# Windowed attention with q/k norm: uniform rotated loop, normalisation ahead of the turns, feature-major output

## The diff under test

The loop of every engine becomes one loop over i from -3 to 33 without a prologue of its own. The turns of the probabilities, and their copies, come in the iteration after their exps. The exps also write their sums (`accum_out`); VectorE takes the reciprocals and multiplies `prob` by them before it is turned. The values product has V as its stationary operand and gives the output feature-major, so that the four turns of `osb` go. One logarithm and one exp serve the roots of q and k together, and so does one `floor`.

```diff
                     def p0_turn(u):
-                        after(pe, "exp0", u)
+                        after(pe, "norm0", u)
...
                     def p1_turn(u):
-                        after(pe, "exp1", u)
+                        after(pe, "norm1", u)
...
-                        after(pe, "res", u - 1)
-                        for q in range(2):
-                            for s in range(4):
-                                for blk in range(2):
-                                    r = blk * BQ
+                        after(pe, "oT", u - 1)
+                        for s in range(4):
+                            for blk in range(2):
+                                for q in range(2):
+                                    r, z = blk * BQ, q * HD
                                     v = V if blk else VA
-                                    last = nc.tensor.matmul(psPO[r:r + BQ, 1 + q, s * (HD + 1):(s + 1) * (HD + 1)],
-                                                            probT[:, q, s, r:r + BQ], v[:, u % VRING, 2 * s + q, :],
-                                                            start=True, stop=True, tile_position=(0, r))
+                                    last = nc.tensor.matmul(psP[z:z + HD, 1, s * P + r:s * P + r + BQ], v[:, u % VRING, 2 * s + q, 0:HD],
+                                                            probT[:, q, s, r:r + BQ], start=True, stop=True, tile_position=(0, z))
                         last.then_inc(W["values"], 1)
-
-                    def o_turn(u):
-                        after(pe, "osb", u)
-                        for c in range(4):
-                            last = nc.tensor.transpose(psP[:, 1, c * P:(c + 1) * P],
-                                                       osb[:, 2 * c:2 * c + 2, :].rearrange("p h d -> p (h d)"), idt[:])
-                        last.then_inc(W["o_turn"], 1)
...
TensorE's loop (the prologue of 14 calls is gone):
+                    for i in turns:
+                        if inside(i + 2):
                             k_mm(i + 2)
+                        if inside(i):
                             k_turn(i)
+                        if inside(i - 1):
+                            p0_turn(i - 1)
+                            p1_turn(i - 1)
+                        if inside(i):
+                            scores(i)
+                        if inside(i - 1):
+                            values(i - 1)
                         if inside(i + 3):
                             h_turn(i + 3)
+                        if inside(i + 2):
+                            v_mm(i + 2)
+                        if inside(i + 3):
+                            q_mm(i + 3)
...
                             y_mm(i - 1)
...
                             q_turn(i + 1)
-                        if inside(i):
-                            p0_turn(i)
-                            p1_turn(i)
ScalarE:
-                    def log(u, a, x):
...
-                    def rnorm(u, a, x):
...
+                    def log(u):
+                        after(act, "ssm", u)
+                        nc.scalar.activation(lns[:], ss[:], ACT.Ln, scale=65536.0).then_inc(W["ln"], 1)
+
+                    def rnorm(u):
+                        after(act, "ln", u)
+                        after(act, "q_done", u - 1)
+                        after(act, "k_norm", u - 1)
+                        nc.scalar.activation(rn[:], lns[:], ACT.Exp, scale=-0.5, bias=rnbias[:]).then_inc(W["rn"], 1)
...
                             last = nc.scalar.activation(prob[:, q, s, :], psS[:, q, s * P:(s + 1) * P], ACT.Exp,
-                                                        bias=negmax[:, q, s:s + 1])
+                                                        bias=negmax[:, q, s:s + 1], accum_out=rec2[:, q, s:s + 1])
...
+                    for i in turns:
                         if inside(i):
                             qT_copy(i)
                         if inside(i + 2):
                             squares(i + 2, 0, "q")
+                            squares(i + 2, 1, "k")
+                        if inside(i - 1):
+                            pT_copy(i - 1, 0)
+                            pT_copy(i - 1, 1)
                         if inside(i + 1):
                             v_copy(i + 1)
                         if inside(i + 2):
+                            log(i + 2)
+                            rnorm(i + 2)
+                        if inside(i):
+                            exps(i, 0)
                         if inside(i + 3):
                             h_copy(i + 3)
                         if inside(i - 1):
                             oT_copy(i - 1)
                         if inside(i):
                             exps(i, 1)
VectorE (reciprocals and the old normalise are gone):
+                    def floor(u):
+                        after(dve, "q_ss", u)
+                        after(dve, "k_ss", u)
+                        nc.vector.tensor_scalar(ss[:], ss[:], 1e-24, None, ALU.max).then_inc(W["ssm"], 1)
+
+                    def normalise(u, q):
+                        after(dve, f"exp{q}", u)
+                        nc.vector.reciprocal(rec2[:, q], rec2[:, q]).then_inc(W[f"rec{q}"], 1)
+                        after(dve, f"rec{q}", u)
+                        nc.vector.tensor_tensor(prob[:, q], prob[:, q], rec2[:, q].unsqueeze(2).to_broadcast([P, 4, P]),
+                                                ALU.mult).then_inc(W[f"norm{q}"], 1)
...
+                        if inside(i - 2):
+                            residual(i - 2)
                         if inside(i + 2):
                             rotary(i + 2, 1, t2, "q_sin", "q_sum")
+                        if inside(i - 1):
+                            normalise(i - 1, 1)
+                        if inside(i + 2):
+                            sums(i + 2, 0, "q")
                         if inside(i):
                             kT_copy(i)
                         if inside(i + 2):
                             sums(i + 2, 1, "k")
+                            floor(i + 2)
+                            after(dve, "q_sq", i + 2)
+                            rotary(i + 2, 0, t1, "q_cos", "q_done")
                         if inside(i):
                             neg_max(i, 0)
                             neg_max(i, 1)
                         if inside(i + 2):
                             k_norm(i + 2)
+                        if inside(i + 3):
+                            h_copy(i + 3)
...
+                        if inside(i):
+                            normalise(i, 0)
GpSimd:
-                    for u in range(2, NT):
+                    for u in range(NT):
                         q_sum(u)
+                        q_scale(u)
                         k_rotary(u)
-                        q_scale(u)
                         k_sum(u)
```

More of the change, by code:

```diff
@@ L260, in bass_macaron @@
             "h_turn", "q_mm", "k_mm", "v_mm", "q_turn", "k_turn", "scores", "p0_turn", "p1_turn", "values", "o_turn", "y_mm",
-            "h_act", "h_dve", "q_sq", "k_sq", "q_ln", "k_ln", "q_rn", "k_rn", "qT", "kT", "exp0", "exp1", "pT0", "pT1",
-            "v", "oT", "q_cos", "q_sin", "q_ss", "k_ss", "q_ssm", "k_ssm", "k_norm", "max0", "max1", "rec", "osb", "res",
-            "q_sum", "q_done", "k_rot", "k_done", "va", "vw0", "vw1")}
+            "h_act", "h_dve", "q_sq", "k_sq", "qT", "kT", "exp0", "exp1", "pT0", "pT1",
+            "v", "oT", "q_cos", "q_sin", "q_ss", "k_ss", "k_norm", "max0", "max1", "rec", "osb", "res",
+            "norm0", "norm1", "rec0", "rec1", "ln", "rn", "ssm", "q_sum", "q_done", "k_rot", "k_done", "va", "vw0", "vw1")}
         n_w = {k: 0 for k in W}
@@ L285, in windowed_attention @@
             for name in W:
-                n_w[name] += NT
+                n_w[name] += 0 if name in ("osb", "o_turn", "rec") else NT
+            turns = range(-3, NT + 2)
             def inside(u):
@@ L389, in values @@
                         pe.wait_ge(W["va"], landed(u))
-                        after(pe, "res", u - 1)
-                        for q in range(2):
-                            for s in range(4):
-                                for blk in range(2):
-                                    r = blk * BQ
+                        after(pe, "oT", u - 1)
[3 more added lines that the diff above has]
+                                    r, z = blk * BQ, q * HD
                                     v = V if blk else VA
-                                    last = nc.tensor.matmul(psPO[r:r + BQ, 1 + q, s * (HD + 1):(s + 1) * (HD + 1)],
-                                                            probT[:, q, s, r:r + BQ], v[:, u % VRING, 2 * s + q, :],
-                                                            start=True, stop=True, tile_position=(0, r))
+                                    last = nc.tensor.matmul(psP[z:z + HD, 1, s * P + r:s * P + r + BQ], v[:, u % VRING, 2 * s + q, 0:HD],
```

(120 more changed lines are left out.)

3 lines of the change are left out of this document (removed).

## The computation

```python
h = shift_token(x)                       # second half of the features from the token before
q, k, v = split(h @ wqkv)                # 8 heads of 64
q = l2norm(q) * qs
k = l2norm(k) * ksc
q, k = rotary_xpos(q, k)
# windows of 64 queries, each sees its own and the previous 64 keys
sim = einsum('bhwid,bhwjd->bhwij', bq, bk)
sim = where(mask, -max, sim)
attn = softmax(sim, axis=-1)
out = einsum('bhwij,bhwjd->bhwid', attn, bv)
x = x + o @ wo
```

## The kernel as it stood

| | |
|---|---|
| median of three runs | 2705.54 us |
| profiled execution | 2711.12 us |
| its span in the profile | 2709.3 us |
| TensorE busy | 2250.0 us (83%) |
| VectorE busy | 1905.4 us (70%) |
| ScalarE busy | 1485.6 us (55%) |
| GpSimd busy | 1291.6 us (48%) |

### Profiler output for the unedited kernel

The page is one execution under the profiler, slowest core; times in us unless marked ns, Lnnn a source line. Parts: engine busy times, 40 slices in busy tenths (PEclk is TensorE's granted clock), DMA queues, the critical chain, the costliest instruction groups (busy, mean ns, idle before and its releaser), DMA issues. The chain is left out here.

```text
span 2709.3 us, 76988 instructions
## 1 busy us (share of the span) xinstructions
PE 2250.0 (83%) x28564; PEld 1627.0 (60%) x28564; DVE 1905.4 (70%) x4815; ACT 1485.6 (55%) x4197; POOL 1291.6 (48%) x1360
## 2 busy tenths in 40 slices
PE   2999988999779999999899978999792471997084
PEld 1777675777666777776577766777681251654042
DVE  5777666777655677676777755777676762997982
ACT  2788745888556566665688844888652012333011
POOL 1777515777363333332677713777550272112056
PEclk9999989999899999999999989999996595998577
DMA  2111111111212222221111110111104022001012
GB/s 82 33 38 38 33 40 24 38 38 39 62 44 62 59 57 58 57 60 46 33 38 38 37 47 16 37 38 37 26 1 122 13 40 42 2 2 46 17 29 34
DMA packets 119039, 108.41 MB, mean 40 GB/s; under 512 B 39568, under 2 KB 96912, under 8 KB 117904
## 3 DMA queue, kind: packets, MB, share of 16 engines
q1 hardware_dynamic: 107408, 95.10, 13.8%
q0 software_dynamic: 11264, 8.40, 2.4%
HBM read 27.01 MB, written 12.58 MB: 15 GB/s over the span
## 5 line engine op out<-in xcount | busy, mean ns | idle before, releaser
L726 POOL TENSOR_TENSOR t<-qn,comb 128x512 f32<-128x512 f32 x256 | 322.1, 1282 | 130.8 <-DVE qn L633 130.8
L712 POOL TENSOR_TENSOR t<-t 128x256 f32<-128x256 f32 x256 | 180.9, 729 | 266.7 <-DVE t L582 266.7
L1095 POOL TENSOR_TENSOR qk<-t 128x512 f32<-128x512 f32 x128 | 161.2, 1284 | 298.7 <-issue 278.8
L510 ACT ACTIVATE prob<-psS,negmax 128x128 f32<-128x128 f32 x1024 | 279.4, 392 | 5.3 <-DVE negmax L627 5.3
L591 DVE COPY kRs<-psS 128x512 f32<-128x512 f32 x128 | 88.5, 691 | 213.9 <-PE psS L346 213.9
L1007 DVE TENSOR_TENSOR t<-psF,VA 128x1024 f32<-128x1024 f32 x128 | 155.7, 1218 | 80.6 <-PE psF L839 76.5
L517 ACT COPY probT<-psPO 128x512 f32<-128x512 f32 x256 | 149.0, 583 | 67.3 <-PE psPO L375 66.2
L712 POOL TENSOR_TENSOR qk<-t 128x256 f32<-128x256 f32 x256 | 183.4, 742 | 0.3
L582 DVE TENSOR_TENSOR t<-psF,comb 128x512 f32<-128x512 f32 x256 | 173.7, 678 | 6.9 <-ACT sq L470 5.0
L599 DVE TENSOR_REDUCE ss<-sq 128x8 f32<-128x512 f32 x256 | 172.7, 675 | 7.0 <-ACT sq L470 7.0
L627 DVE TENSOR_REDUCE negmax<-psS 128x4 f32<-128x512 f32 x256 | 164.5, 684 | 10.7 <-PE psS L365 8.8
(11 more groups left out here) (348 smaller groups left out, 6394.2 us busy)
## 6 DMA issues: line engine op xcount, KB each, us to landing
VA<-V SPq DMA_DIRECT2D x256, 130.0 KB, 2.4
VW<-V SPq DMA_DIRECT2D x256, 65.0 KB, 2.3
VW<-V SPq DMA_DIRECT2D x256, 32.5 KB, 1.9
comb<-in_rope_a SPq DMA_DIRECT2D x4, 1024.0 KB, 6.6
yd<-Z SPq DMA_DIRECT2D x8, 512.0 KB, 4.0
H<-Z SPq DMA_DIRECT2D x128, 31.8 KB
WA<-in_wqkv SPq DMA_DIRECT2D x3, 768.0 KB, 4.2
E<-in_ew SPq DMA_DIRECT2D x2, 1024.0 KB, 8.0
```

The costliest lines, as they stand in the source:

```text
L510: last = nc.scalar.activation(prob[:, q, s, :], psS[:, q, s * P:(s + 1) * P], ACT.Exp, bias=negmax[:, q, s:s + 1])
L712: return nc.gpsimd.tensor_tensor(out[:, a, :, 32 * h:32 * h + 32], x[:, a, :, 32 * h:32 * h + 32], y[:, a, :, 32 - 32 * h:64 - 32 * h], AL ...
L726: last = nc.gpsimd.tensor_tensor(out[:, 1], qn[:, 1], comb[:, u % TPB, x, 1].unsqueeze(1) .to_broadcast([P, HG, HD]), ALU.mult)
L1095: last = nc.gpsimd.tensor_tensor(qk2[:, u % 2, :, :, 32 * h:32 * h + 32], t1[:, :, :, 32 * h:32 * h + 32], t2[:, :, :, 32 - 32 * h:64 - 32 ...
```

## Expected

TensorE was taken to bound the kernel before at 8.33 us a step, a cross-engine loop after: 7.5 us, with eight sums 8.3 to 9.1, taken as 8.7. 64 x 0.37 = 24 us more, plus about 1 us a call: 2730 us, range 2688 to 2772.

## Timing with the edit

The edit cost 2.9% of the run time.

The changed kernel takes 2784.99 us (median of four runs, 2776.99 to 2788.15) against 2705.32 us: ratio 1.0287, interval 1.0275 to 1.03, so 80 us slower.

A forecast was written before the change was run, and what follows sets the result against it.

The forecast's parts named there:

- What sets the end: Windowed attention: TensorE limits before, 148.24 of 150 us busy; after, a loop closes across engines, 8.3 to 9.1 us.
- The way through the loop, and the size of a step: Exps 1, normalise 1, sums of q, kRs copy, scores, maximum 0, exps 0, copies: 7.5 us; step taken as 8.7.
- The number of steps: Windowed attention: 64 steps, each 0.37 us longer, so 24 us more.
- The sums written by the exps: ScalarE's eight exps each write a sum at 0.1 to 0.2 us, 0.8 to 1.6 us a step.
- Contention between normalisation and GpSimd: Normalisation with both inputs in SBUF and GpSimd, half expected to get in each other's way: 0.2 to 0.5 us on top.
- TensorE's and VectorE's own work: Per step: TensorE loses four osb turns, 0.43 us, leaving about 7.9; VectorE has 7.2 us of work instead of 6.6.
- The start of a call: The uniform start, without the hand-set prologue, adds about 1 us a call.
- The way to the other side: Sums under 0.05 us, normalisations free, loop under TensorE's 7.9 us: 2680 us; chance of faster 0.27.

## Looking back

### Why the prediction failed in size, and what its direction owed to luck

The forecast was slower, 2730 us (2688 to 2772); 2784.99 us came out.

- **What sets the end.** It said that TensorE bounds the kernel before and that, after the change, a loop across engines would: the copy of the turned k into SBUF (`kRs`), which the scores need, stands on VectorE behind the normalisation of the previous step's probabilities, and that behind the exps. The kind of limit was right, and so was the part from the normalisation over the k copy to the scores. The main cause of the outcome is such a loop across the engines' in-order programs: exps of half 0 (half 0 and 1 are the halves of the heads), ScalarE's copy of the shifted input hB behind them, q product, output projection, addition to Z, rotary product, normalise 1, sums of q, k copy, scores, maxima. It takes 9.01 us. TensorE's busy time in 150 us fell from 148.24 to 134.17 us, it waits 0.47 us for the k copy, and a step takes these 9.01 us instead of 8.34. The four turns that were removed bought nothing, since the engine that they relieved no longer limits.

- **The way through the loop, and the size of a step.** It took 8.7 us; 9.01 was measured, so the loss of a step was sized at 0.37 and is 0.67 us. The loop was summed as exps of half 0, copies, exps of half 1, normalise 1, sums, k copy, scores, maximum. The trace shows another, longer branch: ScalarE's copies that TensorE needs (the shifted input hB, the turned output oT) had been put behind the exps of half 0, so the q product, then the output projection, then the addition to Z, which heads VectorE's iteration, all came before normalise 1. The exps of half 1 ended at about 243.5 us, while their reciprocal started only at 244.43. That was the step of the forecast that failed: it followed one way through the loop and did not follow the in-order programs of ScalarE and TensorE between the exps and the addition to Z. Its own way, by the rows of that same step, takes 9.01 - 0.9 = 8.1 us, less than the 8.34 us of before. So that its sum came out on the slower side was in part luck: it had priced the sums of the exps too high.

- **The number of steps.** It multiplied by 64. The block runs twice and there are 128 steps; every row of the page said so with its counts (128 k copies). With 128 its own 0.37 us would have given 47 us of loss and, with 1 us a call for the start, about 2757 us: 27 us of the 55 us by which the forecast missed, the rest being the size of the step and of the start.

- **The sums written by the exps.** Taken as 0.1 to 0.2 us each. In the kernel after, one exp starts every 0.34 us, before about 0.26: 0.08 to 0.09 us each, 0.7 us for eight. The forecast's 7.5 us without them becomes 8.2 us with that price, not 8.3 to 9.1. With the exps writing no sums the kernel took 2757.99 us, 27 us less, the most that the removal of a single part gave back, though each was cheaper than assumed.

- **Contention between normalisation and GpSimd.** It was given 0.2 to 0.5 us on top, "as I half expect", but the 8.7 us are the middle of 8.3 to 9.1 without it. It exists: GpSimd's products of k with the rotary tables take 1.48 us each instead of 1.28, and a normalisation of 0.69 us was stretched to 1.80 us when it started just behind such a product. The Trainium skill, "SBUF — State Buffer", section "Who interferes with whom", says that a VectorE instruction with two SBUF inputs contends with a GpSimd instruction that reads SBUF; the traces agree, with these numbers. But replacing the two multiplications by reductions with one SBUF input gave only 2775.54 us, 9.5 us less, with the step still at 9.01 us, as the other branch of the loop is as long. With the copies of hB and oT moved ahead of exps and maxima alone it was 2769.98 us, 15 us less. With both it was 2726.08 us: 59 us less, of the 80. So the two lie on branches of nearly one length that hide each other, and together they account for three quarters of the loss.

- **TensorE's and VectorE's own work.** Taking the four turns out was to save TensorE 0.43 us a step, down to 7.9. Its busy time over the whole kernel fell from 2250.0 to 2215.9 us, 0.27 us a step, so about 8.1 us would be left. VectorE's 7.2 us of work do not follow from the forecast's own terms, which add up to 7.0 to 7.1; 120.17 of 150 us busy at 9.01 us a step are 7.2.

- **The start of a call.** Forecast as 1 us a call, measured 2.3 us (35.1 instead of 32.8).

- **The way to the other side**, that sums under 0.05 us and free normalisations bring the kernel to 2680 us, did not come: a sum costs 0.08 to 0.09 us, and even with the multiplications' contention gone and the copies ahead a step was 8.53 us.

What is left open: the last 20 us (8.53 instead of 8.34 us a step). By the trace of that run the loop is exps, both reciprocals and the operations in place of the normalisations, sums of q, k copy, scores, values product and oT copy; that these and the exps' sums carry the 20 us is argued from rows, and no run took the sums out there. With the k copy moved ahead of the sums of q, the addition to Z late and hB copied before the exps, the copy waited 0.89 us for TensorE and the kernel still took 2748.48 us, so freeing that copy alone does not bring back the time of before. No run put it ahead of normalise 1, and none reached the 7.9 us a step at which TensorE alone was to limit. The separate share of the joined roots was not run.

### What to carry to other kernels

Before work is taken off the limiting engine, list for the operation that starts its next step what now stands ahead of it on its own in-order engine, and follow each of those back through the other in-order programs, all branches and not the first that closes. When two branches of a loop are nearly equally long, take both away in one run: alone they gave 9.5 and 15 us, together 59. An operation whose result starts another engine's long row is a candidate for a place ahead of the softmax's exps: here that move alone, for the copies of hB and oT, was worth 15 us.

### What the runs showed of the hardware that was not expected

- An exp of 128x128 that also writes its row sums starts another instruction, ACTIVATION_READ_ACCUMULATOR (209 ns on average on its row), which overlaps the next exp; what it costs is the distance between exps, 0.34 instead of about 0.26 us.
- The hold-up between a VectorE multiplication with both inputs in SBUF and GpSimd's products goes by whole instructions and either way round: 0.69 us became 1.38 and 1.80 us in two orders of the program, and in a third GpSimd's product became 1.79 us (1.28 before) while the multiplication took its 0.69. Where GpSimd's instruction was running first, the multiplication ended 0.54 to 0.55 us behind that instruction's end, whether it had been waiting for 0.2 us or for over 1 us (1.38 us: end at 243.12, GpSimd's at 242.57; 1.50 us: 245.64 and 245.10; 1.80 us: 249.72 and 249.17).
- Whether this costs time hangs on the order of the program. With the copies of hB and oT ahead of the exps, replacing the multiplications brought 2769.98 us down to 2726.08 us. In the order in which only hB is copied ahead of the exps, the addition to Z comes late and the k copy stands ahead of the sums of q, it brought nothing: 2748.48 us with them, 2749.88 us without. That order had been reached from 2770.23 us by swapping the k copy and the sums of q, with no work added or taken; how much of those 22 us came from the earlier k copy and how much from the shifted contention, no run separates.
